# Routed expert tiles: five full-height products for the second weights, the experts' numbers read in mid-loop, and hinted loop jumps

## The chip, the core and the metric

The kernel runs on one core of one Trainium2 chip. A core has a matrix engine (TensorE, with its own weight loads), a vector engine (VectorE), a scalar engine (ScalarE), a general one (GpSimd) and an engine that here only issues transfers (SyncE). Each engine is fed by a sequencer of its own, which also does the register arithmetic, the branches and the waits on semaphores. The metric is device time in microseconds (us), the median of several runs.

## The reference

4096 tokens of 256 values go through six residual steps: a dense layer with routed low-rank additions, an attention with 16 heads and ReLU weights, the dense layer again, a mixture of experts, a gated smearing along the sequence, and the mixture of experts again. The change is in the mixture of experts. For each token x (normalized) it is:

```python
scores = sigmoid(gate_w @ x) + gate_b            # 16 experts
weights, indices = top_k(scores, 4)              # 4 experts a token
shared_out = silu(x @ w1_shared) * (x @ w3_shared) @ w2_shared
h1, h2 = x @ w1_routed[e], x @ w3_routed[e]      # 256 -> 176, for each chosen e
h3 = silu(h1 * h2)
y_e = h3 @ w2_routed[e]                          # 176 -> 256
out = shared_out + sum(weights_e * y_e)
```

## The kernel before

A mixture of experts has two stages. `spread` computes the shared expert for 32 tiles of 128 tokens, chooses four experts for each token, and writes each token's row four times to a table in HBM, in which each expert has a region of its own (GpSimd, indirect transfers, L991). Meanwhile the routed weights are loaded (SyncE, L1260) and each is split in a rounded part (`hi`, ScalarE, L1069) and what is left (`lo`, VectorE, L1110). For the second weights the `lo` part is made at the end of the stage from a second load of them (L1268, L1182), through four buffers in turn; two of the buffers are free only when the scattering of the rows is past them. At the end a table tells for each of 144 tiles of 128 rows where its rows begin and which expert they belong to (`tile_row`, `tile_expert`). The stage ends when every engine is done (L1054 is its block).

`routed_tiles` then works off the 144 tiles. A product of two fp32 values is made from three: hi by hi, lo by hi, hi by lo. For tile i:

- SyncE loads the rows (L1332), TensorE turns x with two products against the unit matrix (L1419), ScalarE rounds it (`xT_hi`, L1350), VectorE makes `xT_lo` (L1379).
- TensorE makes both first products at once, 352 columns, in six products (two blocks of 128 rows by three, L1435). ScalarE copies one half (`first`, L1364), VectorE multiplies it with the other (`hid_in`, L1391), ScalarE applies Silu (`hid`, L1368).
- TensorE turns the 176 hidden values in two pieces of 88 (L1427), ScalarE rounds them (`hT_hi`, L1357), VectorE makes `hT_lo` (L1384), and TensorE makes the second product in six (two blocks of 88 rows by three, L1446). VectorE copies the result out (L1400) and GpSimd scatters it (L1459).

The tiles are interleaved: in its step i an engine does its share of tiles i, i-3, i-1 and i-4, in the order in which the code has them. TensorE's step is: turn x of i, turn the hidden value of i-3, first products of i-1, second products of i-4. The weights are picked by a register with the expert's number. At the start of each eight steps (p equal to 0) TensorE's sequencer reads 11 such numbers (7 at the start of the stage, 4 at its end) out of the table (`loads`, L1314). Every engine has its own loop of eight steps a pass: `steps` (L28 to L39) writes out the first 16 steps, then loops 16 times (L35), then writes out a tail. Other stages use `steps` too, with two steps a pass.

## Time and profile before

| | |
|---|---|
| median of 3 runs | 1969.03 us (1968.86 to 1970.07) |
| the profiled execution | 1970.24 us |
| its span, from the first instruction to the last | 1968.5 us |
| mean granted TensorE clock | 0.875 |
| TensorE busy (products) | 1506.9 us, 77% |
| TensorE weight loads | 1209.2 us, 61% |
| VectorE busy | 1299.0 us, 66% |
| ScalarE busy | 789.7 us, 40% |
| GpSimd busy | 677.1 us, 34% |
| first routed stage, first x turned | 843.5 us |
| second routed stage, first and last x turned | 1573.9 us, 1884.3 us |

A share of busy time is a mean over the stages; each stage has its own limit. A time in a row is where an instruction starts, counted from the span's start. On TensorE the products overlap, so the distance from one start to the next tells more than the recorded duration. A row with `q` behind the engine is its sequencer's.

### The profile page before, as it was taken

What the parts mean: (1) busy time and instruction counts of PE and PEld (TensorE: products, weight loads), DVE (VectorE), ACT (ScalarE), POOL (GpSimd) and SP (SyncE); (2) the same over time, 40 slices, a digit from 0 to 9 for tenths busy, and PEclk for the clock granted to TensorE, in tenths of its full rate; (3) what the DMA queues carried; (4) which work ended last, traced back from release to release, by engine and by line L of the source; (5) the groups of instructions that cost most, each with busy time, mean ns of one, the idle gap of its engine ahead of it and who ended that gap; (6) DMA issues with size and microseconds to landing.
All of it is one profiled execution on the core that took longest, in us unless ns stands there. A gap on an engine that the chain in (4) does not pass through costs nothing. (4 is left out here: it accounts for less than half of the span.)

```text
span 1968.5 us, 40157 instructions
## 1 busy us (share of the span) xinstructions
PE 1506.9 (77%) x10176; PEld 1209.2 (61%) x10177; DVE 1299.0 (66%) x3568; ACT 789.7 (40%) x1949; POOL 677.1 (34%) x762
## 2 busy tenths in 40 slices
PE   3969899999777655289999955787656199999940
PEld 3958333333776644189999952444545099999940
DVE  5854577777667656556666649885656466666658
ACT  1224465556212444045555531112544055555520
POOL 0000344443200477724444430000576634444420
PEclk9989899999888777589999987888877599999975
DMA  6027433331000354434444445201344444444457
GB/s 210 1 85 249 125 80 96 92 86 47 0 1 26 102 169 160 166 103 121 120 121 120 120 141 204 86 0 38 129 150 157 159 114 120 120 120 120 123 196 276
DMA packets 178290, 228.76 MB, mean 116 GB/s; under 512 B 67128, under 2 KB 136088, under 8 KB 178072
## 3 DMA queue, kind: packets, MB, share of 16 engines
q1 hardware_dynamic: 146516, 149.17, 26.4%
q0 software_dynamic: 26112, 73.44, 10.2%
q10 hardware_dynamic: 5584, 5.25, 0.8%
q8 instruction: 34, 0.56, 0.1%
q14 instruction: 44, 0.36, 0.1%
HBM read 133.36 MB, written 98.83 MB: 118 GB/s over the span
## 5 line engine op out<-in xcount | busy, mean ns | idle before, releaser
L1459 POOL DMA_INDIRECT y_rows<-moe_routed_y,moe_routed_dest x288 | 275.7, 957 | 381.1 <-DVE moe_routed_y L1400 371.4
L991 POOL DMA_INDIRECT expert_rows<-moe_spread_router_rows,moe_spread_router_slot_i x192 | 199.9, 1041 | 429.0 <-DVE moe_spread_router_slot_i L983 373.5
L1435 PE MATMUL moe_routed_ps_h<-moe_w_hi,moe_routed_xT_hi 128*128 x576 | 212.2, 368 | 0.5 <-DVE moe_routed_xT_lo L1379 0.5
L612 ACT ACTIVATE at_w<-at_s 128x1024 f32<-128x1024 f32 x192 | 155.6, 811 | 125.9 <-PE at_s L672 121.9
L1379 DVE TENSOR_TENSOR moe_routed_xT_lo<-moe_routed_ps_x,moe_routed_xT_hi 128x256 fp32r<-128x256 f32 x288 | 122.1, 424 | 111.7 <-ACT moe_routed_xT_hi L1350 111.7
L1435 PE MATMUL moe_routed_ps_h<-moe_w_lo,moe_routed_xT_hi 128*128 x576 | 187.6, 326 | 0.0
L1435 PE MATMUL moe_routed_ps_h<-moe_w_hi,moe_routed_xT_lo 128*128 x576 | 187.5, 326 | 0.0
L1419 PE MATMUL moe_routed_ps_x<-ident,moe_routed_rows 128*128 128x128 f32 x576 | 114.1, 279 | 78.8 <-DMA moe_routed_rows<-expert_rows 71.4
L1391 DVE TENSOR_TENSOR moe_routed_hid_in<-moe_routed_first,moe_routed_ps_h 128x176 f32<-128x176 f32 x288 | 97.1, 337 | 107.6 <-ACT moe_routed_first L1364 105.7
L691 PE MATMUL at_o<-at_w,at_v 128*32 128x512 f32 (+3 forms) x1536 | 166.4, 506 | 0.0
L1446 PE MATMUL moe_routed_ps_y<-moe_w_hi,moe_routed_hT_hi 88*128 x576 | 162.8, 283 | 0.3
L1446 PE MATMUL moe_routed_ps_y<-moe_w_lo,moe_routed_hT_hi 88*128 x576 | 162.6, 282 | 0.0
L1446 PE MATMUL moe_routed_ps_y<-moe_w_hi,moe_routed_hT_lo 88*128 x576 | 161.5, 280 | 0.0
L1364 ACT ACTIVATE moe_routed_first<-moe_routed_ps_h 128x176 f32<-128x176 f32 x288 | 91.3, 317 | 152.4 <-PE moe_routed_ps_h L1435 152.3
L1368 ACT ACTIVATE moe_routed_hid<-moe_routed_hid_in 128x176 f32<-128x176 f32 x288 | 101.0, 351 | 118.5 <-DVE moe_routed_hid_in L1391 118.5
L1350 ACT CAST moe_routed_xT_hi<-moe_routed_ps_x 128x256 fp32r<-128x256 f32 x288 | 102.7, 357 | 103.5 <-PE moe_routed_ps_x L1419 103.4
L648 DVE SCALAR_TENSOR_TENSOR at_w<-at_s,at_mask 128x1024 f32<-128x1024 f32 (+3 forms) x128 | 104.4, 823 | 60.3 <-PE at_s L672 49.6
L1400 DVE COPY moe_routed_y<-moe_routed_ps_y 128x256 f32<-128x256 f32 x288 | 122.1, 424 | 5.0 <-PE moe_routed_ps_y L1446 1.6
L1419 PEld LDWEIGHTS moe_routed_ps_x<-ident,moe_routed_rows 128*128 128x128 f32 x576 | 70.4, 143 | 87.3 <-DMA moe_routed_rows<-expert_rows 73.3
L1384 DVE TENSOR_TENSOR moe_routed_hT_lo<-moe_routed_ps_t,moe_routed_hT_hi 88x256 fp32r<-88x256 f32 x288 | 118.1, 410 | 1.5 <-ACT moe_routed_hT_hi L1357 1.5
L1435 PEld LDWEIGHTS moe_routed_ps_h<-moe_w_hi,moe_routed_xT_hi 128*128 128x128 f32 x576 | 109.8, 191 | 3.3 <-issue 1.8
L1435 PEld LDWEIGHTS moe_routed_ps_h<-moe_w_hi,moe_routed_xT_lo 128*128 128x128 f32 x576 | 110.4, 192 | 0.0
(256 smaller groups left out, 3732.3 us busy)
## 6 DMA issues: line engine op xcount, KB each, us to landing
moe_routed_rows<-expert_rows SPq DMA_DIRECT2D x288, 128.0 KB, 2.1
parts<-pr_parts SPq DMA_DIRECT2D x16, 1024.0 KB, 6.0
sm_sm_combine_rows<-y_rows SPq DMA_DIRECT2D x32, 512.0 KB, 4.4
combine_rows<-y_rows SPq DMA_DIRECT2D x32, 512.0 KB, 5.8
Q_staged<-parts SPq DMA_DIRECT2D x192, 64.0 KB
K_staged<-parts SPq DMA_DIRECT2D x192, 64.0 KB
moe_raw<-in_w SPq DMA_DIRECT2D x68, 176.0 KB, 2.8
moe_spread_raw<-in_w SPq DMA_DIRECT2D x64, 88.0 KB
```

The source lines that it names most:

```text
L612: nc.scalar.activation(w[n % W_BUFS][:, :, c:], ps_s[n % S_SLOTS][:, :, c:], ACT.Relu).then_inc(w_ready[0], 1)
L648: done = nc.vector.scalar_tensor_tensor(out=out, in0=s, scalar=0.0, in1=mask[:, 0:GTOK - c].unsqueeze(1).to_broadcast([P, 2, GTOK - c]), o ...
L691: last = nc.tensor.matmul(ps_o[qb][32 * j:32 * (j + 1), c:], v[p][:, kt, j * 2 * HD:(j + 1) * 2 * HD], w[n % W_BUFS][:, j % 2, c:], start= ...
L991: self.nc.gpsimd.indirect_dma_start(out=self.xg[:, :], out_offset=bass.IndirectOffsetOnAxis(ap=self.slot_i[p][:, k, j:j + 1], axis=0), in_ ...
L1350: nc.scalar.copy(xT_hi[p % 2][:, :, :], ps_x[p % 2][:, 0:DIM].rearrange("p (k t) -> p k t", k=KD)).then_inc(xT_hi_ready, 1)
L1379: nc.vector.tensor_tensor(xT_lo[q][:, :, :], ps_x[q][:, 0:DIM].rearrange("p (k t) -> p k t", k=KD), xT_hi[q][:, :, :].bitcast(F32), ALU.su ...
L1384: nc.vector.tensor_tensor(hT_lo[q][:, :, :], ps_t[q][0:HK, 0:2 * P].rearrange("p (k t) -> p k t", k=2), hT_hi[q][:, :, :].bitcast(F32), AL ...
L1400: nc.vector.tensor_copy(y[qn % RING][:, :], ps_y[q][:, 0:DIM]).then_inc(y_filled[qn], 1)
L1419: last = nc.tensor.transpose(ps_x[p % 2][:, k * P:(k + 1) * P], rows[p % RING][:, k * P:(k + 1) * P], ident)
L1435: last = nc.tensor.matmul(ps_h[q][:, 0:2 * HID], xT[a][q][:, k, :], w13[b][:, k, bass.ds(expert, 1), :].rearrange("p a n -> p (a n)"), sta ...
L1446: last = nc.tensor.matmul(ps_y[q][:, 0:DIM], hT[a][q][:, k, :], w2[b][0:HK, k, bass.ds(expert, 1), :].rearrange("p a n -> p (a n)"), start ...
L1459: nc.gpsimd.indirect_dma_start(out=out[:, :], out_offset=bass.IndirectOffsetOnAxis(ap=dest[:, p:p + 1].bitcast(I32), axis=0), in_=y[p % RI ...
```

## The change

There are three parts.

1. *Five products of up to 128 rows.* The 176 hidden values are no longer cut in 88 and 88, but in 128 and 48. The 48 stand twice in the second piece, in places 0 to 47 and 64 to 111 (`hid` is now two pieces of 128, cleared once). After turning and rounding, VectorE replaces the second copy by what the rounding left, in place. The second weights are laid out likewise, with their last 48 rows twice (`stack_rest`), so 256 rows an expert in place of 176. One product over the second piece with the `hi` weights then gives hi by hi and lo by hi together, and one with the `lo` weights gives the rest: five products in place of six. Silu and `hT_lo` are two instructions each.
2. *The experts' numbers in mid-loop.* Eight numbers are read ahead of the fifth step of eight, and the four youngest of the former eight are moved to other registers.
3. *Hints.* The loop of `steps` now asks for a hint of its backward jump, on every engine and in every stage that uses it.

The changed lines (those around them are left out):

```diff
@@ -32,7 +32,7 @@
-    with eng.Fori(head, count // ways) as u:
+    with eng.bass.Fori(head, count // ways, engines=bass.OrderedEngineSet([eng.engine]), hint_back_edge=True) as u:
@@ -818,6 +818,7 @@
+REST = HID - P
@@ -1016,9 +1017,9 @@
-        raw2 = [sb(f"{name}_raw{p}", [HK, 2, DIM]) for p in range(2)]
+        raw2 = [sb(f"{name}_raw{p}", [P, 2, DIM]) for p in range(2)]
...
-        again = [raw2[p][:, :, :] for p in range(2)] + [router.rows[0][0:HK, 2 * p:2 * p + 2, 0:DIM] for p in range(2)]
+        again = [raw2[p][:, :, :] for p in range(2)] + [router.rows[0][:, 2 * p:2 * p + 2, 0:DIM] for p in range(2)]
@@ -1065,7 +1066,7 @@
-                        to = (w13, w2)[j // 2][0][0:(P, HK)[j // 2], j % 2, e, :]
+                        to = (w13, w2)[j // 2][0][:, j % 2, e, :]
@@ -1175,11 +1176,11 @@
-                vec.tensor_copy(tile_expert, router.ps_r[0:1, 2 * P:2 * P + SLOT_TILES])
+                vec.tensor_copy(tile_expert, router.ps_r[0:1, 2 * P:2 * P + SLOT_TILES + 4])
...
-                    vec.tensor_tensor(w2[1][0:HK, :, e, :], again[e % 4], w2[0][0:HK, :, e, :].bitcast(F32), ALU.subtract
+                    vec.tensor_tensor(w2[1][:, :, e, :], again[e % 4], w2[0][:, :, e, :].bitcast(F32), ALU.subtract
@@ -1285,8 +1286,9 @@
-        hid = [sb(f"hid{p}", [P, HID]) for p in range(2)]
-        hT_hi, hT_lo = ([sb(f"hT_{n}{p}", [HK, 2, P], F32R) for p in range(2)] for n in ("hi", "lo"))
+        hid = [sb(f"hid{p}", [P, 2, P]) for p in range(2)]
+        hT_hi, hT_lo = ([sb(f"hT_{n}{p}", [P, k, P], F32R) for p in range(2)] for n, k in (("hi", 2), ("lo", 1)))
+        hid_cleared = sem(name + "_hid_cleared")
@@ -1354,10 +1356,12 @@
-                        nc.scalar.copy(hT_hi[q][:, :, :], ps_t[q][0:HK, 0:2 * P].rearrange("p (k t) -> p k t", k=2)
+                        nc.scalar.copy(hT_hi[q][:, :, :], ps_t[q][:, 0:2 * P].rearrange("p (k t) -> p k t", k=2)
...
+                        if isinstance(i, int) and i == 1:
+                            act.wait_ge(hid_cleared, 1)
@@ -1365,7 +1369,11 @@
-                        nc.scalar.activation(hid[q][:, :], hid_in[:, :], ACT.Silu).then_inc(hid_ready, 1)
+                        nc.scalar.activation(hid[q][:, 0, :], hid_in[:, 0:P], ACT.Silu)
+                        nc.scalar.activation(hid[q][:, 1, :].rearrange("p (a b) -> p a b", a=2)[:, :, 0:REST],
+                                             hid_in[:, P:HID].unsqueeze(1).to_broadcast([P, 2, REST]), ACT.Silu
+                                             ).then_inc(hid_ready, 1)
@@ -1381,8 +1389,10 @@
-                        nc.vector.tensor_tensor(hT_lo[q][:, :, :], ps_t[q][0:HK, 0:2 * P].rearrange("p (k t) -> p k t", k=2),
-                                                hT_hi[q][:, :, :].bitcast(F32), ALU.subtract).then_inc(hT_lo_ready, 1)
+                        nc.vector.tensor_tensor(hT_lo[q][:, 0, :], ps_t[q][:, 0:P], hT_hi[q][:, 0, :].bitcast(F32), ALU.subtract)
+                        rest = hT_hi[q][P // 2:P // 2 + REST, 1, :]
+                        nc.vector.tensor_tensor(rest, ps_t[q][P // 2:P // 2 + REST, P:2 * P], rest.bitcast(F32), ALU.subtract
+                                                ).then_inc(hT_lo_ready, 1)
@@ -1399,18 +1409,32 @@
+                for q in range(2):
+                    cleared = nc.vector.memset(hid[q][:, :, :], 0.0)
+                cleared.then_inc(hid_cleared, 1)
...
-                expert_of = {}
+                old, new = ([pe.alloc_register(f"{name}_{w}_expert{k}") for k in range(size)] for w, size in (("old", 4), ("new", WAYS)))
+                def expert_of(p, tile):
+                    reg = new[tile + 4] if p < 4 else (old + new)[tile]
+                    return nc.snap(reg, engines=[mybir.EngineType.PE], min_val=0, max_val=EXPERTS - 1)
+                pe.reg_load(new[4:WAYS], tile_expert[0:1, 0:4])
...
+                last_terms = [(0, 0, 0, P), (1, 0, 0, P), (0, 1, 0, P), (0, 0, 1, P), (0, 1, 1, P)]
...
-                    if p == 0:
-                        expert_of.update(loads(tile_expert, mybir.EngineType.PE, EXPERTS - 1, u, 4, WAYS - 1))
+                    if p == 4 and live(i, count):
+                        for k in range(4):
+                            pe.reg_mov(old[k], new[k + 4])
+                        pe.reg_load(new, tile_expert[0:1, bass.ds(WAYS * u + 4, WAYS)])
@@ -1424,10 +1448,10 @@
-                            last = nc.tensor.transpose(ps_t[q][0:HK, k * P:(k + 1) * P], hid[q][:, k * HK:(k + 1) * HK], ident)
+                            last = nc.tensor.transpose(ps_t[q][:, k * P:(k + 1) * P], hid[q][:, k, :], ident)
...
-                        n, q, expert = i - 1, (p - 1) % 2, expert_of[p - 1]
+                        n, q, expert = i - 1, (p - 1) % 2, expert_of(p, p - 1)
@@ -1437,15 +1461,15 @@
-                        n, q, expert = i - 4, (p - 4) % 2, expert_of[p - 4]
+                        n, q, expert = i - 4, (p - 4) % 2, expert_of(p, p - 4)
...
-                        for m, (a, b, k) in enumerate(terms):
-                            last = nc.tensor.matmul(ps_y[q][:, 0:DIM], hT[a][q][:, k, :],
-                                                    w2[b][0:HK, k, bass.ds(expert, 1), :].rearrange("p a n -> p (a n)"),
-                                                    start=(m == 0), stop=(m == len(terms) - 1))
+                        for m, (a, b, k, rows_used) in enumerate(last_terms):
+                            last = nc.tensor.matmul(ps_y[q][:, 0:DIM], hT[a][q][0:rows_used, k, :],
+                                                    w2[b][0:rows_used, k, bass.ds(expert, 1), :].rearrange("p a n -> p (a n)"),
+                                                    start=(m == 0), stop=(m == len(last_terms) - 1))
@@ -1568,7 +1592,7 @@
-        tile_row, tile_expert = (sb(n, [1, SLOT_TILES], I32) for n in ("tile_row", "tile_expert"))
+        tile_row, tile_expert = (sb(n, [1, size], I32) for n, size in (("tile_row", SLOT_TILES), ("tile_expert", SLOT_TILES + 4)))
@@ -1607,11 +1631,11 @@
-                return inp["w2"][(j - 2) * HK:(j - 1) * HK, e * DIM:(e + 1) * DIM]
+                return inp["w2"][(j - 2) * P:(j - 1) * P, e * DIM:(e + 1) * DIM]
...
-                return inp["w2"][:, e * DIM:(e + 1) * DIM].rearrange("(k p) n -> p k n", p=HK)
+                return inp["w2"][:, e * DIM:(e + 1) * DIM].rearrange("(k p) n -> p k n", p=P)
@@ -1901,6 +1925,14 @@
+def stack_rest(w):
+    import numpy as np
+    rest = np.concatenate([w[P:HID], np.zeros((P // 2 - REST, w.shape[1]), w.dtype)])
+    return np.ascontiguousarray(np.concatenate([w[0:P], rest, rest]))
@@ -1924,7 +1956,7 @@
-        "w2": c(d["L1_ffn_w2_routed"].transpose(1, 0, 2).reshape(HID, -1)),
+        "w2": stack_rest(d["L1_ffn_w2_routed"].transpose(1, 0, 2).reshape(HID, -1)),
```

TensorE's instructions at the head of the loop in the second routed stage, before (numbered buffers; `ISA` is a fused register instruction, `REGISTER_ALU` a single one):

```order
L1446 MATMUL moe2_routed_ps_y1<-moe2_w2_lo,moe2_routed_hT_hi1 128x256
L35 UNCONDITIONAL_BRANCH
L35 ISA
L1314 TENSOR_LOAD moe2_tile_expert
L1415 ISA
L1417 REGISTER_ALU
L1419 MATMUL moe2_routed_ps_x0<-ident,moe2_routed_rows0 128x128 x2
L1423 REGISTER_ALU
L1427 MATMUL moe2_routed_ps_t1<-ident,moe2_routed_hid1 88x128 x2
L1435 ISA
L1435 MATMUL moe2_routed_ps_h1<-moe2_w13_hi,moe2_routed_xT_hi1 128x352
```

and with the change:

```order
L1470 MATMUL moe2_routed_ps_y1<-moe2_w2_lo,moe2_routed_hT_hi1 128x256
L35 UNCONDITIONAL_BRANCH
L35 BRANCH_PREFETCH_HINT
L35 ISA
L1441 ISA
L1443 MATMUL moe2_routed_ps_x0<-ident,moe2_routed_rows0 128x128 x2
L1447 REGISTER_ALU
L1449 REGISTER_ALU
L1451 MATMUL moe2_routed_ps_t1<-ident,moe2_routed_hid1 128x128 x2
L1459 ISA
L1459 MATMUL moe2_routed_ps_h1<-moe2_w13_hi,moe2_routed_xT_hi1 128x352
```

The read (`TENSOR_LOAD`) has left the head of the loop, a hint has come, and the hidden value is turned into 128 rows in place of 88.

TensorE's instructions around the fifth step of eight in the same loop, before:

```order
L1446 ISA
L1446 MATMUL moe2_routed_ps_y1<-moe2_w2_hi,moe2_routed_hT_hi1 128x256
L1446 MATMUL moe2_routed_ps_y1<-moe2_w2_hi,moe2_routed_hT_lo1 128x256
L1446 REGISTER_ALU
L1446 MATMUL moe2_routed_ps_y1<-moe2_w2_lo,moe2_routed_hT_hi1 128x256
L1419 MATMUL moe2_routed_ps_x0<-ident,moe2_routed_rows0 128x128 x2
L1427 MATMUL moe2_routed_ps_t1<-ident,moe2_routed_hid1 88x128 x2
L1431 REGISTER_ALU
L1435 ISA
```

and with the change:

```order
L1470 ISA
L1470 MATMUL moe2_routed_ps_y1<-moe2_w2_hi,moe2_routed_hT_hi1 128x256
L1470 REGISTER_ALU
L1470 MATMUL moe2_routed_ps_y1<-moe2_w2_lo,moe2_routed_hT_hi1 128x256
L1436 ISA
L1437 TENSOR_LOAD moe2_tile_expert
L1443 MATMUL moe2_routed_ps_x0<-ident,moe2_routed_rows0 128x128 x2
L1451 MATMUL moe2_routed_ps_t1<-ident,moe2_routed_hid1 128x128 x2
L1459 ISA
```

The read stands here now with one fused register instruction ahead of it; in the last products one that took `hT_lo` has gone.

ScalarE's and VectorE's share of one step in the same loop, before (ScalarE, then VectorE):

```order
L1357 CAST moe2_routed_hT_hi1<-moe2_routed_ps_t1 88x256
L1364 ACTIVATE moe2_routed_first<-moe2_routed_ps_h1 128x176
L1368 ACTIVATE moe2_routed_hid1<-moe2_routed_hid_in 128x176
L1349 REGISTER_ALU
L1350 CAST moe2_routed_xT_hi1<-moe2_routed_ps_x1 128x256
```
```order
L1378 REGISTER_ALU
L1379 TENSOR_TENSOR moe2_routed_xT_lo1<-moe2_routed_ps_x1,moe2_routed_xT_hi1 128x256
L1384 TENSOR_TENSOR moe2_routed_hT_lo0<-moe2_routed_ps_t0,moe2_routed_hT_hi0 88x256
L1391 TENSOR_TENSOR moe2_routed_hid_in<-moe2_routed_first,moe2_routed_ps_h0 128x176
L1400 COPY moe2_routed_y1<-moe2_routed_ps_y1 128x256
```

and with the change:

```order
L1359 CAST moe2_routed_hT_hi1<-moe2_routed_ps_t1 128x256
L1368 ACTIVATE moe2_routed_first<-moe2_routed_ps_h1 128x176
L1372 ACTIVATE moe2_routed_hid1<-moe2_routed_hid_in 128x128
L1374 ACTIVATE moe2_routed_hid1<-moe2_routed_hid_in 128x2x48
L1351 REGISTER_ALU
L1352 CAST moe2_routed_xT_hi1<-moe2_routed_ps_x1 128x256
```
```order
L1386 REGISTER_ALU
L1387 TENSOR_TENSOR moe2_routed_xT_lo1<-moe2_routed_ps_x1,moe2_routed_xT_hi1 128x256
L1392 TENSOR_TENSOR moe2_routed_hT_lo0<-moe2_routed_ps_t0,moe2_routed_hT_hi0 128x128
L1394 TENSOR_TENSOR moe2_routed_hT_hi0<-moe2_routed_ps_t0,moe2_routed_hT_hi0 48x128
L1401 TENSOR_TENSOR moe2_routed_hid_in<-moe2_routed_first,moe2_routed_ps_h0 128x176
L1410 COPY moe2_routed_y1<-moe2_routed_ps_y1 128x256
```

Silu has become two instructions (L1372, L1374), and so has `hT_lo` (L1392, L1394), the second of which writes into `hT_hi`.

## Rows read from the trace of the kernel before

**Rows 1.** Busy time of each engine in 262 us of routed stage two.

```profile
1607.00:1869.00 262.00, 258.58 (x1923) 254.70 (x1921) 178.75 (x481) 144.94 (x480) 114.82 (x121) 1.00 0.43 121
```

**Rows 2.** One tile in order of time: start, duration, engine, line, operation.

```profile
1600.77 0.38 PE L1419 MATMUL moe_routed_ps_x<-ident,moe_routed_rows 128*128 128x128 f32 x2
...
1601.03 0.35 ACT L1368 ACTIVATE moe_routed_hid<-moe_routed_hid_in 128x176 f32<-128x176 f32 x1 [0.40 <-DVE moe_routed_hid_in L1391]
...
1601.29 0.36 ACT L1350 CAST moe_routed_xT_hi<-moe_routed_ps_x 128x256 fp32r<-128x256 f32 x1
...
1601.68 0.42 DVE L1379 TENSOR_TENSOR moe_routed_xT_lo<-moe_routed_ps_x,moe_routed_xT_hi 128x256 fp32r<-128x256 f32 x1 [0.28 <-ACT moe_routed_xT_hi L1350]
...
1602.02 0.41 DVE L1384 TENSOR_TENSOR moe_routed_hT_lo<-moe_routed_ps_t,moe_routed_hT_hi 88x256 fp32r<-88x256 f32 x1
...
1602.17 0.28 PE L1446 MATMUL moe_routed_ps_y<-moe_w_hi,moe_routed_hT_hi 88*128 x1
...
1602.30 0.28 PE L1446 MATMUL moe_routed_ps_y<-moe_w_hi,moe_routed_hT_lo 88*128 x1
...
1602.78 0.34 DVE L1391 TENSOR_TENSOR moe_routed_hid_in<-moe_routed_first,moe_routed_ps_h 128x176 f32<-128x176 f32 x1 [0.35 <-ACT moe_routed_first L1364]
...
1602.89 0.38 PE L1419 MATMUL moe_routed_ps_x<-ident,moe_routed_rows 128*128 128x128 f32 x2
...
1603.15 0.35 ACT L1368 ACTIVATE moe_routed_hid<-moe_routed_hid_in 128x176 f32<-128x176 f32 x1 [0.40 <-DVE moe_routed_hid_in L1391]
```

**Rows 3.** Weight loads of both turnings, grouped: busy us, mean ns, idle before.

```profile
L1419 PEld LDWEIGHTS moe_routed_ps_x<-ident,moe_routed_rows 128*128 128x128 f32 x92 | 11.0, 141 | 2.5 <-issue 2.5
L1427 PEld LDWEIGHTS moe_routed_ps_t<-ident,moe_routed_hid 128*88 128x88 f32 x92 | 10.4, 121 | 0.0
```

**Rows 4.** TensorE in order of time, starts of tiles at entry and edge.

```profile
1605.00 0.38 PE L1419 MATMUL moe_routed_ps_x<-ident,moe_routed_rows 128*128 128x128 f32 x2
...
1609.54 0.39 PE L1419 MATMUL moe_routed_ps_x<-ident,moe_routed_rows 128*128 128x128 f32 x2
...
1622.25 0.38 PE L1419 MATMUL moe_routed_ps_x<-ident,moe_routed_rows 128*128 128x128 f32 x2
...
1624.78 0.44 PE L1419 MATMUL moe_routed_ps_x<-ident,moe_routed_rows 128*128 128x128 f32 x2 [0.25 <-issue]
...
1627.01 0.38 PE L1419 MATMUL moe_routed_ps_x<-ident,moe_routed_rows 128*128 128x128 f32 x2
```

**Rows 5.** The sequencer's jump, whole span, then one edge: min/median/max ns.

```profile
L35 PEldq COMPARE_BRANCH  x51: 76/208/233, 71.7 to 1884.7; - x51
...
L35 PEldq COMPARE_BRANCH  x1: 218/218/218, 1622.8 to 1622.8; - x1
```

**Rows 6.** Reads of 7, 4 and 11 numbers on TensorE, by line.

```profile
L1314 PEldq TENSOR_LOAD <-moe_tile_expert x1: 1254/1254/1254, 840.4 to 840.4; - x1
...
L1314 PEldq TENSOR_LOAD <-moe_tile_expert x1: 348/348/348, 1154.4 to 1154.4; - x1
...
L1314 PEldq TENSOR_LOAD <-moe_tile_expert x1: 1326/1326/1326, 1623.2 to 1623.2; - x1
```

**Rows 7.** TensorE's sequencer in one tile, by line.

```profile
L1435 PEldq FUSED_REGOPS  x1: 46/46/46, 1621.5 to 1621.5; - x1
...
L1446 PEldq ALU_OP  x1: 32/32/32, 1622.6 to 1622.6; - x1
```

**Rows 8.** Small operations elsewhere, grouped by form.

```profile
L232 DVE TENSOR_TENSOR ffn_tw<-ffn_ps_lora,ffn_cw 128x128 f32<-128x128 f32 x64 | 14.1, 282 | 0.5
...
L913 ACT COPY moe_spread_router_raw<-moe_spread_ps_h 128x16 f32<-128x16 f32 x64 | 11.0, 171 | 48.9 <-PE moe_spread_ps_h L1212 48.7
```

**Rows 9.** DMA queue of the hardware descriptors, 1546 to 1564: packets, MB, share.

```profile
q1 hardware_dynamic: 2616, 2.52, 45.1%
```

**Rows 10.** End of the second spreading stage: last split, then GpSimd draining.

```profile
1564.44 0.69 DVE L1182 TENSOR_TENSOR moe_w_lo<-moe_spread_router_rows,moe_w_hi 88x512 fp32r<-88x512 f32 x1 [0.70 <-DMA moe_spread_router_rows<-in_w]
...
L1054 POOLq DRAIN  x1: 2666/2666/2666, 1567.7 to 1567.7; - x1
```

## The prediction

> **What bounds the kernel now.** I read the busy shares by stretch first, to find who is full where the change is. In the hardware loop of the second routed stage TensorE works 258.58 of 262 us at the full clock (1.00, so 2.4 GHz); VectorE has 178.75, ScalarE 144.94, GpSimd 114.82 [rows 1]. TensorE is the bound there, and nothing waits for data. The first stage has the same shape.
>
> Then one tile in the order of time, to see what a tile costs and how tight the others are. A tile starts at 1600.77 (x turned) and the next at 1602.89: 2.12 us [rows 2]. The six last products stand between 1602.17 and 1602.89, 0.12 us each (the second starts at 1602.30) [rows 2]. Their recorded 0.28 us is latency; the start-to-start distance counts. There are 144 tiles in each of two stages, 288 in all.
>
> Third, the edge of the loop, which comes every 8 tiles. From 1622.25 the next tile should start at 1624.37; it starts at 1624.78, and the one behind it comes 2.23 later instead of 2.12 [rows 4]. So an edge costs 0.41 + 0.11 = 0.52 us. The entry into the loop costs 0.30: 4.54 for the two tiles from 1605.00 to 1609.54, where 4.24 would do [rows 4]. Why is seen at TensorE's sequencer: it hands out the last piece of the tile at 1622.6 [rows 7], compares and branches for 0.22 from 1622.8 [rows 5], and reads the experts' numbers for 1.33 from 1623.2 [rows 6]. It was 1.77 ahead of the array (1624.37 - 1622.6) and needed 2.18 (1624.78 - 1622.6).
>
> **The sixth product goes.** 0.12 x 288 = 34.6 us, all on the path, provided that a tile is still bound by TensorE, now at 2.00. The first tiles of a stage run at 1.2 GHz, but hardly any last product is among them. The contraction over 128 rows instead of 88 I price at nothing: the products over 88 rows and 256 columns start 0.12 apart, which is their columns' time, and x turned over 128 rows shows no other pace than the hidden value turned beside it.
>
> **The turning of the hidden value** gets 128 columns of weights in place of 88. Its weight load grows from 121 to 141 ns, as x's is [rows 3]; the loads run beside the products. Bounds: 0 and 2 x 20 ns x 288 = 11.5 us. I take 0, since x's pair, with its 141 ns loads, already runs at the pace of the products.
>
> **Two halves on ScalarE and VectorE.** Durations: ScalarE takes 0.171 for 16 elements [rows 8] and 0.36 for 256 [rows 2], 0.78 ns an element, so the halves of 128 and 96 take 0.31 and 0.29 in place of 0.35. VectorE's operation on 128 elements out of PSUM is in the profile: 0.282 [rows 8], twice in place of 0.41. Neither gets full: rows 1 spans 15 passes of 8 tiles, so ScalarE has 144.94 / 120 = 1.21 a tile and VectorE 1.49, and with 0.25 and 0.15 more they stay at 1.46 and 1.64 of 2.00. What could bind is the ring through both, because each serves in order: VectorE's product of the halves (hid_in) releases ScalarE's Silu after 0.37 (1602.78 to 1603.15); Silu holds xT_hi back by 0.26 (1601.03 to 1601.29); xT_lo starts 0.39 after that (1601.68), hT_lo 0.34 later (1602.02) [rows 2]. An instruction starts about 0.09 before the former ends. New ring, start to start: 0.37, the two Silus 0.23 + 0.20, 0.39, 0.34, then two hT_lo halves of 0.20 each to the next hid_in: 1.93. Below 2.00, by 0.07. So xT_lo of the next tile is later against its tile's start, and TensorE waits for nothing: before, xT_lo lands 1.33 after its tile's start (1601.68 + 0.42 - 1600.77) and is needed only behind the next tile's turnings, over 2.12 after it. Silu ends later by 0.17 (0.43 for the pair, 0.26 before) against a tile shorter by 0.12, so it lands at about 1.61, and is needed after 2.00. The in-place hT_lo half and the clearing of hid (once) add nothing else.
>
> **The experts' numbers.** The read (8 numbers, with one fused register instruction for four moves) now stands ahead of the fifth tile of eight, the jump has no read. How far the sequencer is ahead is set by xT_lo, for which it waits before the first products of a tile: it passes at 1621.5 and is through the tile at 1622.6, 1.1 later [rows 7]. The pass is 1.37 after the tile's start before and 1.65 after the change; one more register move and one product less cancel. Lead at the tile's end: 2 x 2.00 - 1.65 - 1.10 = 1.25. The read needs itself + 0.40: beside it the 2.18 above hold 0.85, of which the comparison's 0.22 and about as much for the loop's own register work go. The trace has reads of 4, 7 and 11 numbers on TensorE: 0.35, 1.25, 1.33 [rows 6]; I take 1.2 for 8. Gap 1.6 - 1.25 = 0.35, with the slower tile behind it 0.46. Bounds: a lead of 1.25 with a read of 0.35 costs nothing; with 1.43, 0.7. A stage has 17 such reads behind a full lead: 7.8 us. Before it has 15 edges x 0.52 + 0.3 on entry = 8.1. Gain 0.3 a stage, 0.6 in all (+7.8 x 2 to -4 x 2).
>
> **The jump itself** takes 0.4 from the comparison at 1622.8 to the read at 1623.2 [rows 5, 6]. No hint stands in the trace; between nothing and a comparison's 0.22 it leaves the jump under 0.7, and the lead is 1.25, so it vanishes in the routed loop. In the other loops, TensorE's 51 jumps take 0.208 at the median, 0.233 at most [rows 5], and behind the one at 1622.8, which ends at 1623.02, work goes on within 0.2, so there is no long fetch for a hint to save. 0, between -1 and +3. The Trainium skill, "Runtime: NRT & Kernel Launch", section "Instruction fetch mechanics", says that a taken branch out of the window of two pages must fetch its target before work goes on. [...]
>
> **Wider loads of w2.** Each expert's second weights come with 128 x 2 rows in place of 88 x 2, 45% more. At the end of the spreading stage experts 2 to 15 are read again between 1546 and 1564, where that queue's packets take 45.1% of 16 engines [rows 9]; VectorE splits the last at 1564.44 + 0.69 = 1565.1, but the stage ends with GpSimd's drain, 1567.7 + 2.67 = 1570.4 [rows 10]. Slack 5.3. If the 18 us grow by the full 45%, 8.2, the end moves 2.9; if only the waits grow, 0. The scatters beside them get slower too. I take +1 a stage, +2 in all, bounds 0 and +6.
>
> **Sum.** -34.6 - 0.6 + 0 + 2 = -33.2. The profiled execution took 1970.24 around a span of 1968.5; it becomes 1937.0. The runs' median is 1969.03, so 1935.8: I say 1936.
>
> **Rivals.**
> - B, the ring binds below the old pace. If the second Silu and the second hT_lo half cost their whole durations (0.29, 0.28) and not 0.20, the ring is 2.10 and a tile too: 0.02 x 288 = 5.8 saved, 1969.03 - 5.8 + 1.4 = 1964.6. For it: a margin of only 0.07. Against: every pair on either engine in rows 2 overlaps.
> - C, slower than before. No instruction of the ring overlaps the next: 0.37 + 0.31 + 0.29 + 0.39 + 0.42 + 0.28 + 0.28 = 2.34, 0.22 x 288 = 63 over before, with the 1.4 of the other terms 2034. It decides from a ring of 2.12 on. Against: xT_lo (0.42) is followed after 0.34. The Trainium skill, "VectorE: DVE Perf Modes", in its section on the TRN2 errata, says that the memory latency is paid between instructions, so that many small ones pay it each; that speaks for splitting being dear, and the trace agrees as far as durations go (0.282 for half of 0.42's elements).
> - D, turning the hidden value pays its wider load: +11.5, 1947. For it: the load grows. Against: x's pair. By the Trainium skill, "TensorE: Matmul & The Clock Gate", section "LDWEIGHTS (loading the stationary operand)", a load takes its columns over 1.2 GHz, as an estimate 33 ns more each and 19 us in all; the rows say 20 ns.
> - E, the new place of the read does not do what it says: read 1.43 and the jump no longer covered, 17 x 0.8 + 15 x 0.3 = 18.1 a stage against 8.1: +20, 1956.
> - F, jumps or reads cost nothing at all: -15 more, 1921 to 1930.
>
> **How the numbers follow.** The forecast 0.66 (1931 to 1942), B 0.12, C 0.03, D 0.08, E 0.06, F 0.05. 1929 to 1957 leaves out B, C and most of F. A difference under 0.2%, 4 us, is no change to this measurement: 0.02, the upper part of B. Slower is C, 0.03; faster the rest, 0.95.
>
> **What would show it.** Right: tiles 2.00 apart in the routed loop, five last products 0.12 apart, hid_in to hid_in of VectorE 2.00 with idle time left before it, weight loads of 141 ns for the hidden value, one gap of about 0.35 every 8 tiles before the fifth tile and none at the jump, the routed stage starting 0 to 3 us later behind the last product of spreading. Wrong: TensorE idle before the x or the first products with ScalarE or VectorE named as releaser (B, C), h turned more than 0.22 for the pair (D), two gaps in eight tiles (E), none (F).

## The result, and the profile after

The changed kernel takes 1955.51 us at the median of four runs (1953.66 to 1956.03), beside 1969.38 for the kernel before on the same chip: a ratio of 0.9928, 95% interval 0.991 to 0.9945. It is 14 us faster, and 33 were forecast. The profiled execution took 1956.03 us around a span of 1954.3, 14.2 less than before.

13.4 of these 14.2 us lie in the two routed stages. In the profile of the changed kernel, the turnings of x and the last kind of last product in the first stage, then in the second (duration, then the start of the first and of the last):

```profile
L1443 PE MATMUL moe_routed_ps_x<-ident,moe_routed_rows x288: 270/272/476, 845.9 to 1148.5; 128*128 128x128 f32 x144
...
L1470 PE MATMUL moe_routed_ps_y<-moe_w_lo,moe_routed_hT_hi x288: 274/281/297, 855.8 to 1156.3; 128*128 x144
...
L1443 PE MATMUL moe_routed_ps_x<-ident,moe_routed_rows x288: 270/272/475, 1566.1 to 1869.5; 128*128 128x128 f32 x144
...
L1470 PE MATMUL moe_routed_ps_y<-moe_w_lo,moe_routed_hT_hi x288: 274/281/297, 1576.0 to 1877.3; 128*128 x144
```

The same for the second stage of the kernel before; its first stage ran from 843.5 to 1161.0:

```profile
L1419 PE MATMUL moe_routed_ps_x<-ident,moe_routed_rows x288: 270/273/477, 1573.9 to 1884.4; 128*128 128x128 f32 x144
...
L1446 PE MATMUL moe_routed_ps_y<-moe_w_lo,moe_routed_hT_hi x288: 274/282/287, 1583.3 to 1891.4; 88*128 x144
```

317.5 us became 310.4 and 311.2: 7.1 and 6.3 less, 13.4 together. 17.6 each were forecast.

TensorE's busy time in 262 us of the second routed stage, which answers to [rows 1] (sum, TensorE, weight loads, VectorE, ScalarE, GpSimd, clock):

```profile
1607.00:1869.00 262.00, 256.51 (x1851) 248.68 (x1850) 195.53 (x617) 157.20 (x619) 118.23 (x123) 1.00 0.45 123
```

It still looks full. The records of products overlap (starts 0.12 apart, durations 0.28), so that a wait of 0.1 us between two of them doesn't show as idle time. TensorE in order of time shows the waits, against [rows 2, 4]:

```profile
1605.65 0.38 PE L1443 MATMUL moe_routed_ps_x<-ident,moe_routed_rows 128*128 128x128 f32 x2
...
1607.52 0.28 PE L1470 MATMUL moe_routed_ps_y<-moe_w_hi,moe_routed_hT_hi 128*128 x1
1607.63 0.28 PE L1470 MATMUL moe_routed_ps_y<-moe_w_lo,moe_routed_hT_hi 128*128 x1
1608.27 0.41 PE L1443 MATMUL moe_routed_ps_x<-ident,moe_routed_rows 128*128 128x128 f32 x2 [0.36 <-DVE moe_routed_xT_lo L1387]
...
1610.46 0.38 PE L1443 MATMUL moe_routed_ps_x<-ident,moe_routed_rows 128*128 128x128 f32 x2
...
1622.65 0.38 PE L1443 MATMUL moe_routed_ps_x<-ident,moe_routed_rows 128*128 128x128 f32 x2
...
1625.31 0.41 PE L1443 MATMUL moe_routed_ps_x<-ident,moe_routed_rows 128*128 128x128 f32 x2 [0.38 <-DVE moe_routed_xT_lo L1387]
```

The last products are about 0.12 apart, as forecast. Tiles are 2.00 apart only behind a stall: 2.62 to 1608.27, then 2.19, and 2.66 to 1625.31. From 1608.27 to 1625.31 eight tiles take 17.04, and over five such passes (1591.37 to 1676.25) 16.98 on the mean, where the forecast had 16.46 and the kernel before 17.5. The gap stands where it was foretold, before the fifth tile of eight, but the releaser named in brackets is VectorE's xT_lo, not "issue" as in [rows 4].

So I looked at VectorE and ScalarE in one tile of the changed kernel (start, duration, engine, line, operation; in brackets the idle time before):

```profile
1600.16 0.34 DVE L1401 TENSOR_TENSOR moe_routed_hid_in<-moe_routed_first,moe_routed_ps_h 128x176 f32<-128x176 f32 x1
...
1600.54 0.31 ACT L1372 ACTIVATE moe_routed_hid<-moe_routed_hid_in 128x128 f32<-128x128 f32 x1 [0.87 <-DVE moe_routed_hid_in L1401]
...
1600.75 0.27 ACT L1374 ACTIVATE moe_routed_hid<-moe_routed_hid_in 128x96 f32<-128x96 f32 x1
...
1600.93 0.35 ACT L1352 CAST moe_routed_xT_hi<-moe_routed_ps_x 128x256 fp32r<-128x256 f32 x1
...
1601.31 0.42 DVE L1387 TENSOR_TENSOR moe_routed_xT_lo<-moe_routed_ps_x,moe_routed_xT_hi 128x256 fp32r<-128x256 f32 x1 [0.47 <-ACT moe_routed_xT_hi L1352]
...
1601.65 0.28 DVE L1392 TENSOR_TENSOR moe_routed_hT_lo<-moe_routed_ps_t,moe_routed_hT_hi 128x128 fp32r<-128x128 f32 x1
...
1601.95 0.29 DVE L1394 TENSOR_TENSOR moe_routed_hT_hi<-moe_routed_ps_t,moe_routed_hT_hi 48x128 fp32r<-48x128 f32 x1
...
1602.27 0.34 DVE L1401 TENSOR_TENSOR moe_routed_hid_in<-moe_routed_first,moe_routed_ps_h 128x176 f32<-128x176 f32 x1
```

hid_in starts at 1600.16 and again at 1602.27: 2.11. Each step starts as soon as the one before permits: Silu 0.38 behind hid_in, the second Silu 0.21, xT_hi 0.18, xT_lo 0.38, the first hT_lo half 0.34, the in-place half 0.30, hid_in 0.32. The last of them is the hid_in of the next tile, so this is a closed ring, and it is slower than TensorE's 2.00. Once in eight tiles ScalarE jumps, between the second Silu and xT_hi, and that step takes 0.29 in place of 0.18:

```profile
1617.61 0.27 ACT L1374 ACTIVATE moe_routed_hid<-moe_routed_hid_in 128x96 f32<-128x96 f32 x1
1617.90 0.37 ACT L1352 CAST moe_routed_xT_hi<-moe_routed_ps_x 128x256 fp32r<-128x256 f32 x1
```

The ring's pace in the trace is 2.107 seven times and 2.24 once, 16.99 us in eight tiles, which is what the kernel takes. Its own read of numbers puts TensorE behind the ring; it catches up at 2.00 a tile and then waits for the ring again.

### The profile page after: what moved, and what is told of

Its sections match the earlier page's. It is cut to its first block and busy times, and to the rows that moved or that the text cites. A ratio compares the mean times of both kernels' runs of the same rounds, so it can differ in the third digit from the quotient of the medians.

```text
span 1954.3 us, 40717 instructions
## 1 busy us (share of the span) xinstructions
PE 1486.3 (76%) x9888; PEld 1177.8 (60%) x9889; DVE 1330.1 (68%) x3860; ACT 807.3 (41%) x2237; POOL 678.2 (35%) x762
## 5 line engine op out<-in xcount | busy, mean ns | idle before, releaser
L1372 ACT ACTIVATE moe_routed_hid<-moe_routed_hid_in 128x128 f32<-128x128 f32 x288 | 89.5, 311 | 240.1 <-DVE moe_routed_hid_in L1401 238.8
L1470 PE MATMUL moe_routed_ps_y<-moe_w_hi,moe_routed_hT_hi 128*128 x576 | 162.9, 283 | 2.0 <-DVE moe_routed_hT_hi L1394 2.0
L1470 PE MATMUL moe_routed_ps_y<-moe_w_lo,moe_routed_hT_hi 128*128 x576 | 150.1, 281 | 0.0
L1459 PEld LDWEIGHTS moe_routed_ps_h<-moe_w_hi,moe_routed_xT_hi 128*128 128x128 f32 x576 | 109.4, 190 | 13.4 <-issue 3.2
L1470 PEld LDWEIGHTS moe_routed_ps_y<-moe_w_hi,moe_routed_hT_hi 128*128 128x128 f32 x576 | 108.3, 188 | 3.3 <-issue 3.3
L1451 PE MATMUL moe_routed_ps_t<-ident,moe_routed_hid 128*128 128x128 f32 x576 | 110.1, 273 | 0.0
L1459 PEld LDWEIGHTS moe_routed_ps_h<-moe_w_lo,moe_routed_xT_hi 128*128 128x128 f32 x576 | 109.3, 190 | 0.0
L1470 PEld LDWEIGHTS moe_routed_ps_y<-moe_w_lo,moe_routed_hT_hi 128*128 128x128 f32 x576 | 108.5, 188 | 0.0
```

The source lines that it names most:

```text
L1451: last = nc.tensor.transpose(ps_t[q][:, k * P:(k + 1) * P], hid[q][:, k, :], ident)
L1459: last = nc.tensor.matmul(ps_h[q][:, 0:2 * HID], xT[a][q][:, k, :], w13[b][:, k, bass.ds(expert, 1), :].rearrange("p a n -> p (a n)"), sta ...
L1470: last = nc.tensor.matmul(ps_y[q][:, 0:DIM], hT[a][q][0:rows_used, k, :], w2[b][0:rows_used, k, bass.ds(expert, 1), :].rearrange("p a n -> ...
```

## The experiments

All ratios are to the kernel before on the same chip, with a 95% interval. I call the theory above R (the ring sets the pace). Its rival S was my first reading of the gap before the fifth tile: that TensorE's read of the experts' numbers there costs what is missing.

**1. The in-place half behind hid_in (rest_behind).** VectorE's order in a tile changes, nothing else (here in short).

```diff
 xT_lo; hT_lo (first half)
-rest = ps_t - rest            # in place, partitions 64 to 111
 hid_in = first * ps_h
+rest = ps_t - rest
 y = ps_y
```

> Theory R (the ring through ScalarE and VectorE sets the pace): in the changed kernel hid_in, the two Silus, xT_hi, xT_lo and the two hT_lo halves follow one another in 0.372 + 0.392 + 0.383 + 0.341 + 0.294 + 0.325 = 2.107 us, and seven of these with one of 2.24 at ScalarE's jump make the 16.99 us per eight tiles. Here VectorE does the in-place half behind hid_in, so the ring loses about 0.31: 1.80, under TensorE's 2.00. Eight tiles then take 16.0 to 16.3, 0.7 to 1.0 less, 36 times: 1920 to 1931 us. Theory S (the read of the experts' numbers ahead of the fifth tile costs 0.6 us on TensorE's sequencer every eight tiles, and that is the whole loss): the read stands where it stood, so the gap of 2.6 before the fifth tile stays and the time too, 1955 +- 2.

Measured: 0.9862 (0.9846 to 0.9879), 1944.1 us. TensorE's turnings of x, around the fifth tile:

```profile
1613.59 0.38 PE L1445 MATMUL moe_routed_ps_x<-ident,moe_routed_rows 128*128 128x128 f32 x2
...
1615.99 0.41 PE L1445 MATMUL moe_routed_ps_x<-ident,moe_routed_rows 128*128 128x128 f32 x2 [0.23 <-issue]
...
1618.15 0.38 PE L1445 MATMUL moe_routed_ps_x<-ident,moe_routed_rows 128*128 128x128 f32 x2
```

Tiles fall to 2.00, so R holds for the tile. The time is above R's range of 1920 to 1931, because the read now shows: 2.40 and 2.16 in place of 2.00, with nothing named as releaser. S, by which nothing should have changed, is out as the whole account.

**2. No read in the loop (no_read).**

The kernel leaves out the read, so every tile takes the numbers of the first eight.

```diff
-    for k in range(4): pe.reg_mov(old[k], new[k + 4])
-    pe.reg_load(new, tile_expert[0:1, bass.ds(WAYS * u + 4, WAYS)])
```

> Leaves out the read in the loop: every tile takes the expert numbers of the first eight. Theory S: the gap before the fifth tile goes, 0.6 us every eight tiles, 36 times: 1955 - 20 = 1935. Theory R: ScalarE and VectorE keep 2.107 a tile and 2.24 at the jump, the wait of TensorE only moves or spreads over the tiles: 1955 +- 2, eight tiles still 16.99.

Measured: 0.9911 (0.9889 to 0.9933), 1953.4 us; most tiles are 2.10 or 2.11 apart, and eight take 17.0. S falls: the read, with a gap of 0.4 us before the fifth tile, costs the changed kernel nothing that these runs can tell, because TensorE would wait for the ring anyway.

**3. Both (no_read_rest_behind).**

> Both edits: no read in the loop (every tile takes the first eight expert numbers) and the in-place half behind hid_in. Theory R: TensorE alone is left, 2.00 a tile, eight tiles 16.0, about 1920; what it gains over the kernel with the read is what the read costs once the ring is out of the way (0 to 0.35 each, 0 to 13 us). Theory S: as with the read alone left out, 1935.

Measured: 0.9751 (0.9729 to 0.9773), 1923.3 us. With the ring out of the way by rest_behind the read costs about 21 us, and none before: two limits behind each other, and R's 0 to 13 for it was too low. The 21 us are not the price of the read as such, since rest_low (7) has the same read at the same place and no gap. In rest_behind the in-place half ends at 1614.3, TensorE's sequencer hands out the last products only then, and its read starts at 1615.0, 0.6 ahead of the next tile's due start (1613.59 + 2.00). In rest_low it starts at 1603.1, 0.9 ahead of 1604.00. The read is longer in rest_behind too (median 802 ns, 644 in rest_low):

```profile
L1439 PEldq TENSOR_LOAD <-moe_tile_expert x36: 595/802/947, 850.9 to 1848.6; - x36
```

**4. The kernel before with five last products (before_five).** `enumerate(terms)` becomes `enumerate(terms[:5])` for the last products.

> The kernel before with the sixth last product left out (the second low part of the second weights is missing from the result), all else as before. Theory R: the old ring is 1.765 us, so the tile falls from 2.12 to 2.00 and the edge of 0.52 stays: -34 us, 1935. Rival: something else than the two new halves stands just under 2.1 us (rows, scatter or the old ring), and the tile stays at 2.10 or so: 1955 to 1965.

Measured: 0.9872 (0.9855 to 0.9888), 1945.9 us, 25 less and not 34. Turnings of x around the jump:

```profile
1623.79 0.39 PE L1419 MATMUL moe_routed_ps_x<-ident,moe_routed_rows 128*128 128x128 f32 x2
...
1626.47 0.43 PE L1419 MATMUL moe_routed_ps_x<-ident,moe_routed_rows 128*128 128x128 f32 x2 [0.52 <-issue]
...
1628.58 0.38 PE L1419 MATMUL moe_routed_ps_x<-ident,moe_routed_rows 128*128 128x128 f32 x2
```

Tiles are 2.00 apart, but the edge costs 0.68 + 0.11 = 0.79 where it cost 0.52 [rows 4]. A shorter tile leaves the sequencer less lead: the read starts 1.06 us ahead of the next tile's due start here (mean of six edges), 1.27 in the kernel before (five edges), and it takes 0.06 longer. So the edge takes back a quarter of what the product gives: 0.27 x 30 edges = 8 us.

**5. and 6. Where the read stands (read_at_gate, two_reads).** Both on rest_behind.

```diff
 if live(i - 3, count): ... turn hid
+if p == 4: reg_mov x4; pe.reg_load(new, ...)       # two_reads: new[0:4] here, new[4:8] at p == 6
 if live(i - 1, count): pe.wait_ge(xT_lo_ready, n + 1) ...
```

> rest_behind (the in-place half behind hid_in) with the read of the eight numbers moved down in the fifth tile, from ahead of the turnings to just ahead of the wait for xT_lo, where the sequencer stands idle about 0.4 us of each tile. Theory L (the read costs what exceeds the sequencer's lead, and the lead is set at that wait): of a read of 0.65 to 0.95 us about 0.4 falls into the wait and the rest into the lead, so the gap of 0.40 + 0.11 before the fifth tile goes and only the jump's 0.1 stays: 16.1 to 16.2 per eight tiles against 16.68, 18 to 20 us less than rest_behind's 1944: 1925 +- 3, as without a read (1923). Rival F (the read itself stops TensorE, wherever it stands): 1944, the gap only moves to the products of the fifth tile.

Measured: 0.9833 (0.9816 to 0.9849), 1938.2 us. That missed: the gap moved to the fifth tile's first products and shrank only to 0.34 (tiles 2.34 apart once in eight). At that place only the turnings' 0.4 us of work is ahead of TensorE.

> As read_at_gate, but four numbers read in the fifth tile and four in the seventh, each ahead of the wait for xT_lo. Theory L: a read of four takes about 0.35 and vanishes wholly in the wait: 1923 to 1925, at most 2 us below read_at_gate. Rival F: two stops in place of one, 1944 or more.

Measured: 0.9767 (0.9745 to 0.979), 1925.5 us. A read of four numbers takes 0.33 us and of eight here 0.59; in halves it hides. Neither L nor F holds as worded: F wanted 1944 or more, and L at most 2 us between the two kernels, where 13 came. A read costs what exceeds the lead at its place, and I had taken the wait's idle time for granted.

**7. The in-place half on partitions 0 to 47 (rest_low).** The stacked weights hold the same 48 rows twice, from row 0 and from row 64, and the Silu fills both. So the sum is the same whether the low part stands in the upper rows or in the lower ones. (The expectation calls them the wrong rows; that was my mistake.)

```diff
-rest = hT_hi[q][P // 2:P // 2 + REST, 1, :]
-... ps_t[q][P // 2:P // 2 + REST, P:2 * P] ...
+rest = hT_hi[q][0:REST, 1, :]
+... ps_t[q][0:REST, P:2 * P] ...
```

> The changed kernel with the second hT_lo half on partitions 0 to 47 in place of 64 to 111, still in place (the low part lands on the wrong rows). In the changed kernel the first half, the in-place half and hid_in start 0.294 and 0.325 us apart, without the overlap of 0.08 that xT_lo and the first half show. If the start at partition 64 is what stops the overlap: 0.20 to 0.22 and 0.24 apart, ring about 1.94, TensorE's 2.00 and the read's gap bound, eight tiles 16.6 to 16.8, 1940 to 1950. If it is the writing in place, or the number of partitions: no change, ring 2.107, 1955 +- 2.

Measured: 0.9743 (0.9727 to 0.9759), 1920.1 us, better than any expectation and than both kernels. VectorE in one tile:

```profile
1615.30 0.42 DVE L1387 TENSOR_TENSOR moe_routed_xT_lo<-moe_routed_ps_x,moe_routed_xT_hi 128x256 fp32r<-128x256 f32 x1 [0.45 <-ACT moe_routed_xT_hi L1352]
1615.64 0.28 DVE L1392 TENSOR_TENSOR moe_routed_hT_lo<-moe_routed_ps_t,moe_routed_hT_hi 128x128 fp32r<-128x128 f32 x1
1615.84 0.27 DVE L1394 TENSOR_TENSOR moe_routed_hT_hi<-moe_routed_ps_t,moe_routed_hT_hi 48x128 fp32r<-48x128 f32 x1
1616.05 0.34 DVE L1401 TENSOR_TENSOR moe_routed_hid_in<-moe_routed_first,moe_routed_ps_h 128x176 f32<-128x176 f32 x1
...
1617.20 0.43 DVE L1387 TENSOR_TENSOR moe_routed_xT_lo<-moe_routed_ps_x,moe_routed_xT_hi 128x256 fp32r<-128x256 f32 x1 [0.47 <-ACT moe_routed_xT_hi L1352]
```

The three start 0.20 and 0.21 apart, not 0.30 and 0.32; xT_lo to xT_lo is 1.90 here, as the ring catches up behind ScalarE's jump. The turnings of x, and the reads of the whole run (shortest, median, longest):

```profile
1604.00 0.38 PE L1443 MATMUL moe_routed_ps_x<-ident,moe_routed_rows 128*128 128x128 f32 x2
...
1606.05 0.38 PE L1443 MATMUL moe_routed_ps_x<-ident,moe_routed_rows 128*128 128x128 f32 x2
...
1620.03 0.38 PE L1443 MATMUL moe_routed_ps_x<-ident,moe_routed_rows 128*128 128x128 f32 x2
```

```profile
L1437 PEldq TENSOR_LOAD <-moe_tile_expert x36: 595/644/727, 850.9 to 1827.2; - x36
```

From 1604.00 to 1620.03 eight tiles take 16.03: no gap at the read and only 0.05 at the jump. With a ring that is short enough TensorE is the only bound in this stretch.

**8. The half in a buffer of its own (rest_apart).** `out` is hT_lo[q][64:112, 1, :] in place of rest.

> The changed kernel with the second hT_lo half on partitions 64 to 111 as there, but written to a buffer of its own (the products don't use it, the high part stands in its place). If the writing in place (reading and writing the same addresses) stops the overlap: 0.20 and 0.24 apart, ring about 1.94, 1940 to 1950. If it is the start partition or the number of partitions: ring 2.107, 1955 +- 2.

Measured: 0.9921 (0.9905 to 0.9938), 1955.9 us, the distances 0.294 and 0.325 as in the changed kernel. Writing in place is not the cause.

**9. The half twice in a row (rest_twice).**

> rest_apart with the half on partitions 64 to 111 done twice in a row, into two buffers of its own. If every operation that starts at partition 64 runs without overlap: all three distances (first half to it, it to its twin, twin to hid_in) are 0.29 or more. If only a change of the start partition between two instructions stops the overlap: the twins start about 0.20 apart, the other two distances stay at 0.294 and 0.325. Ring 2.31 to 2.40, time 2000 to 2035 either way.

Measured: 1.0214 (1.0196 to 1.0233), 2013.1 us, in two runs. VectorE (the twins are L1394 and L1396):

```profile
1613.11 0.28 DVE L1392 TENSOR_TENSOR moe_routed_hT_lo<-moe_routed_ps_t,moe_routed_hT_hi 128x128 fp32r<-128x128 f32 x1
1613.41 0.29 DVE L1394 TENSOR_TENSOR moe_routed_hT_lo<-moe_routed_ps_t,moe_routed_hT_hi 48x128 fp32r<-48x128 f32 x1
1613.62 0.29 DVE L1396 TENSOR_TENSOR moe_routed_hT_lo<-moe_routed_ps_t,moe_routed_hT_hi 48x128 fp32r<-48x128 f32 x1
1613.94 0.34 DVE L1403 TENSOR_TENSOR moe_routed_hid_in<-moe_routed_first,moe_routed_ps_h 128x176 f32<-128x176 f32 x1
```

The twins start 0.21 apart, the steps into and out of the pair are 0.30 and 0.32. The ring is 2.31. So it is the change of the start partition between two instructions that stops the overlap, not the upper half itself.

**10. On partitions 32 to 63 (rest_from_32).**

> The changed kernel with the in-place half on partitions 32 to 63 (32 rows; the low part of the rest is wrong). If any start other than 0 stops the overlap: 0.294 and 0.325 as at 64, ring 2.107, 1955. If only a start at 64, in the upper half: 0.197 and 0.198 as at 0, ring 1.88, 1920.

Measured: 0.991 (0.9892 to 0.9928), 1953.1 us, in two runs:

```profile
1612.67 0.28 DVE L1392 TENSOR_TENSOR moe_routed_hT_lo<-moe_routed_ps_t,moe_routed_hT_hi 128x128 fp32r<-128x128 f32 x1
1612.97 0.28 DVE L1394 TENSOR_TENSOR moe_routed_hT_hi<-moe_routed_ps_t,moe_routed_hT_hi 32x128 fp32r<-32x128 f32 x1
1613.28 0.34 DVE L1401 TENSOR_TENSOR moe_routed_hid_in<-moe_routed_first,moe_routed_ps_h 128x176 f32<-128x176 f32 x1
```

0.30 and 0.31: a change to 32 costs what a change to 64 does.

**11. rest_low with the reads as before (rest_low_old_reads).** Eleven numbers at the head of the loop.

> rest_low (in-place half on partitions 0 to 47, 1920 us) with the experts' numbers read as before: 11 at the head of the loop, behind the jump. In it a tile stays at 2.00; the kernel before with five products showed 0.80 lost at such an edge. Theory L (what a read costs is what exceeds the lead, and here jump and 11 numbers exceed it): eight tiles 16.8 in place of 16.0, 0.8 x 36 = 29 more: 1945 to 1950. Rival, as the prediction had it (moving the read gains 0.6 us in all): 1921.

Measured: 0.992 (0.9905 to 0.9935), 1955.3 us. Turnings of x around the jump:

```profile
1613.51 0.38 PE L1434 MATMUL moe_routed_ps_x<-ident,moe_routed_rows 128*128 128x128 f32 x2
...
1616.38 0.43 PE L1434 MATMUL moe_routed_ps_x<-ident,moe_routed_rows 128*128 128x128 f32 x2 [0.71 <-issue]
...
1618.59 0.38 PE L1434 MATMUL moe_routed_ps_x<-ident,moe_routed_rows 128*128 128x128 f32 x2
```

The edge costs 0.87 + 0.21 = 1.08 (the one before it 0.84), and in all 35 us more than rest_low, above L's 29. The new place and size of the read, a minor item of the forecast (0.6 us), is worth 35 us once the ring allows it. That price belongs to this kernel: with the split halves the read starts only 0.7 us ahead of the next tile's due start, where it was 1.06 with the old halves (4).

**12. to 14. The hint (before_hint, after_no_hint, rest_low_no_hint).** `eng.Fori(head, count // ways)` against the form with `hint_back_edge=True`.

> The kernel before with the hinted jump in the common helper and nothing else. Theory H0 (a jump of 0.21 us is the comparison and branch alone, nothing is fetched late): 0, the edge of the routed loop stays at 0.52 to 0.55 and the time within 2 us of before. Rival H1 (the hint shortens each jump): the comparison falls below 0.1, the edge to 0.35 to 0.45, -3 to -8 us.

Measured: 1.003 (1.0019 to 1.0041), slower by 6 us. TensorE's jumps, and one piece of the chain of waits:

```profile
L35 PEldq COMPARE_BRANCH  x51: 80/223/252, 70.6 to 1882.7; - x51
...
1920.90 4.08 issue
```

The jump takes 223 ns at the median where it took 208 [rows 5]; the routed stages are longer by 1.9 us together. 4.08 more is one stall of VectorE in the last loop's code that the profile names "issue"; no chain of the changed kernel, of rest_low or of their hintless forms holds a piece like it. Whether it belongs to the hint is open, and where the 6 us between the medians come from is not shown: this profiled execution is 2.4 longer than that of the kernel before.

> The changed kernel with the plain jump in the common helper. In before_hint the hint alone made the kernel 1.003 of before (1.0019 to 1.0041): TensorE's jump took 226 in place of 208 ns and carries one more instruction. Theory (the hint costs about as much here): 0.993 of before becomes 0.990 to 0.991, 1950 to 1953; ScalarE's jump still adds 0.13 to the ring once in eight tiles. Rival (the hint is neutral here, since TensorE waits for the ring and hides its own jump): 1955.5 +- 1.5, ratio 0.992 to 0.994. Rival (the hint helps ScalarE, which sits on the ring): 1958 to 1962.

Measured: 0.9926 (0.9912 to 0.9939), 1955.0 us: no difference to 0.9928.

> rest_low (0.9743 of before, 0.9727 to 0.9759) with the plain jump. Tiles are 2.00 apart without any gap at the jump there, so in the routed loops the hint can cost nothing; what before_hint lost outside them (up to 4 us) would come back. Theory: 0.971 to 0.974. Rival, no effect: 0.974 to 0.976.

Measured: 0.9748 (0.9734 to 0.9761), 1920.0 us: none either. In these two kernels, whose TensorE doesn't run out of lead at a jump, the hint is neutral, and it explains nothing of the shortfall.

## Why the prediction was wrong, point by point

- **The sixth product** goes as forecast: 0.12 each, and a tile of 2.00 wherever TensorE is the bound (4, 7). The contraction over 128 rows costs nothing.
- **The turning of the hidden value** costs nothing, as forecast; D is out. Its weight loads take 141 ns like x's, the value read from [rows 3]:

```profile
L1451 PEld LDWEIGHTS moe_routed_ps_t<-ident,moe_routed_hid 128*128 128x128 f32 x94 | 11.6, 141 | 0.0
L1443 PEld LDWEIGHTS moe_routed_ps_x<-ident,moe_routed_rows 128*128 128x128 f32 x94 | 11.1, 141 | 3.2 <-issue 3.2
```

- **Two halves on ScalarE and VectorE is the step that failed**, in two of its terms: "two hT_lo halves of 0.20 each to the next hid_in". The Silus came out at 0.21 + 0.18, below my 0.23 + 0.20. The halves measured 0.30 and 0.32, so the ring is 2.11 and not 1.93, and "TensorE waits for nothing" fell with the margin of 0.07. The ring had been laid out rightly, step by step. What I had against B, that every pair in [rows 2] overlaps, was evidence about pairs on one start partition; the new half is the only instruction there that starts at another one. Experiment 7 changes that alone and gives back 35 us.
- **B is what happened in the main**: a ring that binds and a tile of 2.10, which had a chance of 0.12. Its terms were not those measured, and that its sum fits is partly luck. B charged 0.09 more for the second Silu and 0.08 for the second half; the second Silu overlaps as in the forecast (0.18), while the halves take 0.10 and 0.12 more, both sides of the in-place one. Its time, 1964.6, was 9 too long since it kept the price of the loop's edge. Under a ring that binds, TensorE's read and jump are free (2): eight tiles take 16.99, not 8 x 2.10 + 0.46 = 17.26, and 0.27 x 36 is 9.7.
- **The experts' numbers** were mis-sized too, the other way. The read of eight took 0.68 us at the median and not 1.2, which I had put near the reads of 7 and 11 in [rows 6]. The changed kernel's reads and jumps:

```profile
L1437 PEldq TENSOR_LOAD <-moe_tile_expert x36: 597/680/725, 853.4 to 1862.4; - x36
...
L35 PEldq COMPARE_BRANCH  x51: 80/223/257, 70.5 to 1870.7; - x51
```

 The lead itself was right: in rest_low TensorE's sequencer passes the wait for xT_lo 1.6 behind its tile's start (1601.6 against 1599.99) and is through the tile at 1602.7, 1.3 ahead of 1604.00, where the forecast had 1.65 and 1.25. So the read fits the lead there: a gap of 0, not 0.46 in eight tiles. Over 17 passes and two stages that is 15.6 us, and 1936 - 15.6 = 1920.4 is close to the 1920.1 of rest_low. The gain was hidden in the changed kernel, so the two errors didn't cancel: the ring took all that lies under 2.11.
- **The jump** is covered, as forecast. ScalarE's jump, which I had not priced, sits on the ring with 0.13 every eight tiles.
- **Wider loads of w2** are not what ends the stage. Last split and drain in the changed kernel, against [rows 10]:

```profile
1556.17 0.69 DVE L1183 TENSOR_TENSOR moe_w_lo<-moe_spread_router_rows,moe_w_hi 128x512 fp32r<-128x512 f32 x1 [0.72 <-DMA moe_spread_router_rows<-in_w]
...
L1055 POOLq DRAIN  x1: 2670/2670/2670, 1559.9 to 1559.9; - x1
```

 The slack is 1559.9 + 2.7 - 1556.9 = 5.7. From the start of the last product of spreading to the first turning is 42.7 and 42.6 us, 42.1 twice before. That is 0.5 to 0.6 a stage where 1 was forecast; what makes it is not shown.
- **The ends of the stage** give a part back. A pass is 0.5 shorter, which would be 8 us in 17 passes, and 7.1 and 6.3 came. The first ten tiles of the second stage take 20.57 us in place of 20.48, with two waits for xT_lo in them, and the last tile's work ends 8.2 in place of 7.4 behind its turning.
- The range, 1929 to 1957, held the time; the likeliest case did not. 1955.5 lies near its upper end, which takes in E, a read that the lead no longer covers (1956). E did not happen, so that the time lies inside is luck.

## What to carry to other kernels

When two engines hand work round in order, write out the ring start to start and compare it with the bound engine's tile; the margin of 0.07 us here was less than the error of one of its terms, and each distance must come from a pair of the same form, start partition included. An engine that reads as 98% busy can still be waiting: look for the releaser named in brackets, then take the suspect away, as in 2. Where two limits lie close together, removing one alone shows little, and the worth of each is only seen with the other gone (2 against 3, 11 against 7).

## What the runs showed of the hardware

- **A change of the start partition costs VectorE its overlap.** Two instructions on one start partition begin 0.20 to 0.21 us apart with durations of 0.28; from partition 0 to 64 or 32 it is 0.30, and back 0.31 to 0.32. That is 0.10 us a change, whether the destination is the source or not.
- **The fixed cost of a split.** 256 elements hold the next instruction back by 0.34, 128 by 0.20 (7): as an estimate from these two, 0.14 for 128 elements and 0.06 fixed. The Trainium skill, "VectorE: DVE Perf Modes", in its section on the TRN2 errata, says that latency is exposed between instructions, so that many small ones pay it each. The trace agrees in kind, though these instructions also read PSUM. The 0.10 of a changed start partition comes on top and was the dearer part here.
- **Reads of numbers on TensorE's sequencer** took 0.33 us for four, 0.59 to 0.80 for eight and 1.32 to 1.46 for eleven (medians of the kernels). The same read of eight was 0.64 in rest_low and 0.80 in rest_behind; why is open.
- **The sequencer's lead is a budget.** The same jump with the same read cost 0.52 us at a tile of 2.12 and 0.79 at 2.00, and the read of eight cost nothing where it started 0.9 ahead of the next tile's due start (rest_low) and 0.5 a time where it started 0.5 to 0.6 ahead (rest_behind).
